# A graph message-passing kernel: splits ahead of the compare's operands, two group loads behind the third Q store, and the last iteration's fetched tiles moved to GpSimd

## The chip, the cores and the metric

One core of a Trainium2 chip. The metric is the device time of one execution in microseconds, the median of several runs. Times inside an execution are counted from the start of its span.

## What is computed

The input is `x` (3125 nodes of 128 channels), 53125 edges (`src`, `dst`, sorted by `dst`, one of them a self loop for each node) and 32 values per edge. After a layer norm and a ReLU two message steps follow, and the result is added to `x`:

```python
h = jnp.maximum(_layernorm(x, axis=-1), 0.0)
for _ in range(2):
    edge_input = concatenate([h[ei], h[ej], edge_attr], axis=-1)
    m_ij = relu(edge_input @ We1 + be1) @ We2 + be2
    h = h + segment_sum(m_ij, ej, num_segments=N)
x = x + h + bias
```

## The kernel before

**Tables.** The first matrix product is split: `h @ We1[0:128]` is a table P (`p_tab`), looked up by source, and `h @ We1[128:256]` a table Q (`q_tab`), looked up by destination. The 25 node tiles of 128 rows are worked in 7 batches (`BATCHES`, the last of one tile). TensorE makes P and then Q (`project`), ScalarE copies each batch out of its bank (`stage_table`, L390), and `q_staged` counts the Q batches. SP stores P's first five batches (L284) and all of Q (L290); ScalarE stores P's last two.

**Groups.** The edges are padded to 104 groups of 512, four tiles each. An iteration works four groups, u = 0 to 3, and a step has 26 iterations. Since the edges are sorted, one group's destinations lie in a window of 64 nodes. SP loads for each group the source indices (L251), the destination row (L255), the edge values (L260) and, behind all Q stores, the window of Q (L266). GpSimd gathers P rows by one indirect DMA per tile (L350): four tiles for u = 0 and 2, three for u = 1 and 3 (`by_dma`), 14 per iteration. It waits at each group for `sum_done` of the group four before, which frees its `gath` buffer.

**Fetched tiles.** The fourth tile of u = 1 and u = 3 is fetched on TensorE: a one-hot of the source ids (VectorE, `build_src_onehot`, L892) is multiplied with the whole table P, which is kept in SBUF as three bf16 parts (`p_parts`). The 25 matmuls (`fetch_rows`, L632, 128x384) are spread over two groups, 12 and 13 matmuls, and VectorE adds the three parts up (`join_rows`, L899). The ids are spread over the partitions by two transposes (`spread_ids`, L640). The parts come from ScalarE (`part_first`, L396, `first_parts`) and from three VectorE instructions (`split`, L872, L874, L876, `parts_ready`); in step 0 before the first iteration for batches 0 to 3, in its first groups for the rest (`SPLIT_AT`). TensorE's first fetch wants three batches in parts, its second all seven (`PARTS_FOR`).

**A group.** ScalarE makes the picks (`build_picks`, L463, L468) from the destination row. TensorE does the pre-activation (L622), after `picks_built` of its group and `sum_done` of the group two before. VectorE adds the gathered rows (`add_gathered`, L922, output `act_in`, counted by `sum_done`) and builds the message one-hot (`build_sum_onehot`, L908) against window ids that ScalarE has put into bank 2 (L435, `ids_placed`). ScalarE applies ReLU (L473), TensorE sums the messages (`sum_messages`, L652; in step 0 the degree too, L655), VectorE adds them into `msgT` (`add_messages`, L934, L936). From iteration 3 on one finished node tile per iteration is updated (`copy_tile` L479, L480; `update_tiles` L693, L694; `finish_tiles` L959; `split_tiles`), and stored as a row of the tables of the next step; two tiles are left for the end of the step (`tail_out`, L683, L684, L951).

**The order.** Each engine's program is written out by hand. VectorE's prologue waits (L1076 and on) stand ahead of `split_first(range(0, 4))`:

```python
dve.wait_ge(ids_placed, 1)
dve.wait_ge(ids_ready, 2)
dve.wait_ge(msg_zero, 1)
dve.wait_ge(q_prod, len(BATCHES))
dve.wait_ge(pool_norm_done, ...)
split_first(range(0, 4))
build_src_onehot(0, 0, 0)
```

TensorE's prologue waits for all Q batches and for `ids_placed`, transposes W2, waits for ScalarE's copy of it, folds the weights, spreads the first ids and goes into the first iteration. In step 0's last iteration (`closing`) u = 2 and 3 already fetch nothing on TensorE: the fourth tile of u = 3 is gathered by GpSimd (`whole`), and the semaphores of the fetch are moved on by `sem_inc` (L712, L982). `rows_before` gives the number of gathers that a group's semaphore must have seen. Ahead of that iteration VectorE reads three window bases into registers (`bases`, L1090). GpSimd's gathers of a step start when all of that step's P is stored.

Of the kernel before, what the change touches and what calls it, by code (L numbers as in the profile page):

```python
# [8 lines left out]
STEPS = 2  # L9
# [9 lines left out]
U = 4  # L19
ITERS = GROUPS // U  # L20
LAG = 3
FETCHES = 2
SPREAD = U // FETCHES
# [16 lines left out]
LOOP_TILES = ITERS - LAG  # L40
# [5 lines left out]
def gnn_kernel(nc, x, src_groups, dst_groups, dst_row, src_row, group_base, edge_t, we1, be1, we2, be2, bias,  # L46
# [11 lines left out]
    with ctx:  # L58
# [159 lines left out]
        def rows_before(s, i, u):  # L218

            closed = u >= SPREAD and (s > 0 or (isinstance(i, int) and i == ITERS))  # L220
            return by_dma[u] * (s * ITERS + i) + (TILES - by_dma[u]) * closed
# [7 lines left out]
        def _(sp):  # L229
# [55 lines left out]
            for b, (t0, n) in enumerate(BATCHES):  # L285
                if b == 0:
                    for u in range(2, U):
                        load_group(0, 0, u, True)
                sp.wait_ge(q_staged, b + 1)
                sp.dma_start(q_v[0][:, t0:t0 + n, :], base_tab[:, t0:t0 + n, 1, :]).then_inc(q_stored[0], 16)  # L290
# [23 lines left out]
        def _(pool):  # L314
# [50 lines left out]
            with pool.If(flag == 0):  # L365
                for s in range(STEPS):
# [6 lines left out]
                    for u in range(U):  # L373
                        windowed_group(s, ITERS - 1, u, False, whole=s < STEPS - 1 and u >= SPREAD)
            with pool.Else():
# [187 lines left out]
        def _(pe):  # L563
# [137 lines left out]
            def windowed_iteration(s, i, first, tile, first_tile=False, closing=False):  # L701
                for u in range(U):
# [3 lines left out]
                    if u == U - 1 and not closing:  # L706
                        pe.wait_ge(src_onehot_ready, U * (s * ITERS + i) + U)
                        spread_ids(i + 1)
                    if closing and s < STEPS - 1 and u >= SPREAD:
                        if u == SPREAD:  # L710
                            pe.wait_ge(rows_joined, FETCHES * (s * ITERS + i) + 1)
                            pe.sem_inc(rows_fetched, U - SPREAD)  # L712
                    elif not first or (s > 0 and u >= SPREAD):
                        fetch_rows(s, i, u)
# [85 lines left out]
        def _(dve):  # L800
# [175 lines left out]
            def windowed_iteration(s, i, first, tile, first_tile=False, last=False):  # L976
                opening = first and s == 0
                for u in range(U):
                    closing = last and s < STEPS - 1
                    if closing and SPREAD <= u + 1 < U:  # L980
                        if u == SPREAD:
                            dve.sem_inc(src_onehot_ready, U - SPREAD)  # L982
                    elif u < U - 1 and not (opening and u == 1) and not (first and s > 0 and u + 1 < SPREAD):
                        build_src_onehot(s, i, u + 1)
                    build_sum_onehot(s, i, u, opening)
                    if u >= 1 or not first:
# [9 lines left out]
                    if u == U - 1 and tile and not first_tile and s < STEPS - 1:  # L996
                        split_tiles(s, i - LAG - 1)
                    if closing and u == PE_GROUPS[-1]:
                        dve.wait_ge(rows_fetched, U * (s * ITERS + i) + U)
                        dve.sem_inc(rows_joined, 1)  # L1000
                    elif u in PE_GROUPS:
                        join_rows(s, i, PE_GROUPS.index(u))
# [73 lines left out]
            with dve.If(flag == 0):  # L1076
                dve.wait_ge(ids_placed, 1)
                dve.wait_ge(ids_ready, 2)
                dve.wait_ge(msg_zero, 1)
                dve.wait_ge(q_prod, len(BATCHES))  # L1080
                dve.wait_ge(pool_norm_done, sum(dve_share(n) < n for _, n in BATCHES))
                split_first(range(0, 4))
                build_src_onehot(0, 0, 0)
                for s in range(STEPS):
# [14 lines left out]
                    add_messages(s, bases[1], (s + 1) * GROUPS - 2, (GROUPS - 2) % U, False)  # L1099
                    if s < STEPS - 1:  # L1100
                        split_tiles(s, LOOP_TILES - 1)
                    else:
                        keep_tail(s)
                    add_messages(s, bases[2], (s + 1) * GROUPS - 1, (GROUPS - 1) % U, False)
                    if s < STEPS - 1:
                        build_src_onehot(s + 1, 0, 0)
                    if s < STEPS - 1:
# [55 lines left out]
```

## Time and profile before

| what | value |
|---|---|
| median of 3 runs | 966.67 us (966.07 to 967.14) |
| the profiled execution | 963.89 us, its span 962.1 us |
| TensorE busy | 914.5 us, 95% |
| GpSimd busy | 705.9 us, 73% |
| VectorE busy | 572.6 us, 60% |
| ScalarE busy | 447.4 us, 47% |
| granted TensorE clock, mean | 0.978 |
| chain that ended last | TensorE 49%, DMA 28%, GpSimd 9% |

The busy shares are means over two stages, step 0 (to about 498 us) and step 1. In the rows PE is TensorE, PEld its weight loads, DVE is VectorE, ACT ScalarE, POOL GpSimd, SP the DMA queue of SyncE; PEclk is the granted clock as a share of 2.4 GHz. A row of the timeline can merge several instructions ("x8"); a float32 matmul counts as two.

### The profile page before, as it was taken

Reading aid. Unit: us, or ns where it says so; the run is one execution under the profiler, and the core shown is the slowest. Engines: PE = TensorE matmul, PEld = TensorE weight load, DVE = VectorE, ACT = ScalarE, POOL = GpSimd, SP = SyncE. Lnnn points to the kernel's source line nnn. Section 1 sums busy time; section 2 is a strip of 40 time slices with the busy share of each in tenths; the row PEclk is TensorE's granted clock in tenths of the full one; section 3 lists DMA queues with packets and bytes.
Section 4 is the critical chain, followed back from the end, with each engine's and each line's share of the span. In section 5 each row is a group of like instructions: output and inputs, shape, how many; then the busy total and the mean of one; then the engine's idle time right before and its main releaser. Section 6 shows DMA issues by size and latency. Waiting matters only on the chain.

```text
span 962.1 us, 25543 instructions
## 1 busy us (share of the span) xinstructions
PE 914.5 (95%) x6555; PEld 701.3 (73%) x6555; DVE 572.6 (60%) x1285; ACT 447.4 (47%) x889; POOL 705.9 (73%) x754
## 2 busy tenths in 40 slices
PE   5799999999999999999989999999999999999997
PEld 5477777777777777777767677777777777767775
DVE  7766566566566666665655555655555556556554
ACT  5544444454354354444434444444453544444533
POOL 6777777777777777777637777777777777777774
PEclk9799999999999999999979999999999999999998
DMA  6544444444444444444424444444444444444442
GB/s 190 147 104 110 110 111 116 111 114 114 108 115 112 111 117 110 112 114 112 113 65 106 110 104 113 108 113 104 115 109 108 108 110 110 110 104 114 109 108 58
DMA packets 118470, 106.72 MB, mean 111 GB/s; under 512 B 53654, under 2 KB 86812, under 8 KB 118444
## 3 DMA queue, kind: packets, MB, share of 16 engines
q0 software_dynamic: 23328, 47.82, 20.4%
q1 hardware_dynamic: 81820, 52.42, 20.3%
q10 hardware_dynamic: 13296, 6.17, 2.2%
q8 instruction: 12, 0.20, 0.1%
q14 instruction: 14, 0.11, 0.0%
HBM read 98.11 MB, written 8.19 MB: 110 GB/s over the span
## 4 chain that ended last, share of the span: by engine, by line
PE 49%; DMA 28%; POOL 9%; issue 8%; DVE 4%; ACT 1%; DVEq 1%; SPq 0%; POOLq 0%; ACTq 0%
PE bank L632 22%; DMA gath<-p_tab,src_idx 20%; PE bank L622 10%; PE bank L652 9%; DMA src_idx<-src_groups 9%; POOL gath L350 8%; PE bank L655 2%; PE bank L693 2%; PE bank L694 1%; DVE act_in L922 1%; PE bank L573 1%; PE bank L640 1%; DVE rest L872 0%; SPq L251 0%; DVE src_onehot L892 0%
## 5 line engine op out<-in xcount | busy, mean ns | idle before, releaser
L350 POOL DMA_INDIRECT gath<-p_tab,src_idx x729 | 689.6, 946 | 244.6 <-issue 193.2
L632 PE MATMUL bank<-p_parts,src_onehot 128*128 128x384 bf16 x1300 | 235.2, 333 | 9.9 <-DVE gath L899 4.7
L632 PE MATMUL bank<-p_parts,hT 128*128 128x384 bf16 x1275 | 229.2, 331 | 2.1 <-DVE gath L899 1.4
L922 DVE TENSOR_TENSOR act_in<-bank,gath 128x512 f32<-128x512 f32 x208 | 142.3, 684 | 145.0 <-DMA gath<-p_tab,src_idx 102.8
L473 ACT ACTIVATE act_in<-act_in 128x512 f32<-128x512 f32 x208 | 129.8, 624 | 208.4 <-DVE act_in L922 204.0
L622 PEld LDWEIGHTS bank<-rhs,lhs 97*128 97x128 f32 x1664 | 215.2, 193 | 13.9 <-issue 0.8
L622 PE MATMUL bank<-rhs,lhs 97*128 97x128 f32 x1664 | 221.8, 276 | 0.0
L652 PE MATMUL bank<-onehot,act_in 128*128 128x64 f32 x1664 | 209.0, 268 | 1.7 <-DVE msgT L936 1.6
L652 PEld LDWEIGHTS bank<-onehot,act_in 128*128 128x128 f32 x1664 | 202.6, 192 | 2.2 <-issue 1.9
L632 PEld LDWEIGHTS bank<-p_parts,src_onehot 128*128 128x128 bf16 x1300 | 123.7, 101 | 93.1 <-issue 8.9
L463 ACT ACTIVATE lhs<-dst_rows,window_neg 64x512 f32<-64x512 int32 x208 | 148.2, 712 | 86.0 <-DVE tile_out L972 51.8
L632 PEld LDWEIGHTS bank<-p_parts,hT 128*128 128x128 bf16 x1275 | 121.0, 99 | 79.3 <-issue 5.4
L468 ACT ACTIVATE lhs<-lhs 64x512 f32<-64x512 f32 x208 | 131.1, 630 | 77.0 <-PE bank L655 70.1
L892 DVE TENSOR_TENSOR src_onehot<-bank,node_ids 128x1536 bf16<-128x1536 bf16 x104 | 102.6, 988 | 52.2 <-PE bank L640 40.4
L892 DVE TENSOR_TENSOR hT<-bank,node_ids 128x1536 bf16<-128x1536 bf16 x102 | 99.7, 978 | 0.1
L899 DVE TENSOR_REDUCE gath<-bank 128x128 f32<-128x384 f32 x103 | 56.9, 553 | 55.9 <-PE bank L632 50.9
L908 DVE TENSOR_TENSOR onehot<-rel,bank 128x256 f32<-128x256 f32 x208 | 84.6, 407 | 0.0
L936 DVE TENSOR_TENSOR msgT<-msgT,bank 128x64 f32 x208 | 43.8, 210 | 55.5 <-PE bank L652 23.9
L501 ACT ACTIVATE p_parts<-tile_out 128x128 f32 (+1 forms) x23 | 7.1, 309 | 119.6 <-DVE tile_out L959 119.6
L934 DVE TENSOR_TENSOR deg_one<-deg_one,bank 1x64 f32 x104 | 21.3, 205 | 48.0 <-DVE gath L899 42.3
L655 PE MATMUL bank<-ident,deg_cols 64*1 64x64 f32 x208 | 28.0, 214 | 0.0
L697 PE MATMUL bank<-w,msg_tile 128*128 128x128 f32 x46 | 11.0, 321 | 14.7 <-ACT msg_tile L480 13.6
(88 smaller groups left out, 317.9 us busy)
## 6 DMA issues: line engine op xcount, KB each, us to landing
dst_rows<-dst_row SPq DMA_DIRECT2D x208, 128.0 KB
lhs<-edge_t SPq DMA_DIRECT2D x208, 64.0 KB
gath<-p_tab,src_idx POOLq DMA_INDIRECT x729
rhs<-q_tab SPq DMA_DIRECT2D x208, 32.0 KB
src_idx<-src_groups SPq DMA_DIRECT2D x208, 2.0 KB
q_tab<-base_tab SPq DMA_DIRECT2D x6, 256.0 KB, 3.0
p_tab<-tile_out ACTq DMA_DIRECT2D x23, 64.0 KB
q_tab<-tile_out ACTq DMA_DIRECT2D x23, 64.0 KB
```

The lines of the kernel that those rows point to most:

```text
L350: nc.gpsimd.indirect_dma_start(gath[:, u, j, :], None, p_tab[s], bass.IndirectOffsetOnAxis(ap=src_idx[:, u, j:j + 1], axis=0)).then_inc(ga ...
L463: nc.scalar.activation(picks, dst_rows[:, u, :], ACT.Abs, bias=window_neg[:, bass.ds(k, 1)]).then_inc(dst_far_ready, 1)
L468: nc.scalar.activation(picks, picks, ACT.Relu, bias=1.0, scale=-1.0, accum_out=deg_cols[:, u:u + 1] if s == 0 else None).then_inc(picks_bu ...
L473: nc.scalar.activation(act_in[:, u, :, :], act_in[:, u, :, :], ACT.Relu).then_inc(relu_done, 1)
L622: last = nc.tensor.matmul(bank[PRE_BANK[u]][:, j * C:(j + 1) * C], lhs[:, u, j * P:(j + 1) * P], rhs[:, u, :], start=True, stop=True)
L632: last = nc.tensor.matmul(fetched, src_onehots[u // SPREAD][:, t, :], p_parts[s][:, t, :, :].rearrange("p k c -> p (k c)"), start=(t == 0) ...
L652: last = nc.tensor.matmul(m[:, 0:WINDOW], act_in[:, u, j, :], onehot[:, u, j, :], start=(j == 0), stop=(j == TILES - 1))
L655: last = nc.tensor.matmul(m[0:1, WINDOW:2 * WINDOW], deg_cols[:, u:u + 1], ident[0:WINDOW, 0:WINDOW], start=True, stop=True)
L892: nc.vector.tensor_tensor(src_onehots[u // SPREAD][:, t0:t1, :], src_ids[u // SPREAD].unsqueeze(1).to_broadcast([P, t1 - t0, P]), node_ids ...
L899: nc.vector.tensor_reduce(gath[:, PE_GROUPS[f], TILES - 1, :], fetched.rearrange("p (k c) -> p c k", k=PARTS), AX.X, ALU.add).then_inc(row ...
L908: nc.vector.tensor_tensor(onehot[:, u, :, :], rel[:, bass.ds(k, 1), :].rearrange("p g j -> p (g j)").unsqueeze(2) .to_broadcast([P, TILES, ...
L922: nc.vector.tensor_tensor(act_in[:, u, :, :].rearrange("p j c -> p (j c)"), bank[PRE_BANK[u]][:, :], gath[:, u, :, :].rearrange("p j c -> ...
```

## The change

Four things are moved or left out. On VectorE the waits for `ids_placed` and for the whole Q product go from ahead of the first splits to ahead of the first `build_sum_onehot`. On SP the loads of groups 2 and 3 go from ahead of the first Q store to between the third and the fourth. In the last iteration of step 0 nothing is fetched on TensorE: GpSimd gathers the fourth tile of u = 1 too, VectorE builds no source one-hot and joins nothing there, and the semaphores are moved on at u = 0. And at the end of step 0 `split_tiles` of the last looped tile goes behind the last `add_messages`.

```diff
--- before.py
+++ after.py
@@ -217,7 +217,7 @@
 
         def rows_before(s, i, u):
 
-            closed = u >= SPREAD and (s > 0 or (isinstance(i, int) and i == ITERS))
+            closed = (s > 0 or (isinstance(i, int) and i == ITERS))
             return by_dma[u] * (s * ITERS + i) + (TILES - by_dma[u]) * closed
 
         def outside_flag(eng):
@@ -283,7 +283,7 @@
                 sp.wait_ge(p_staged, b + 1)
                 sp.dma_start(p_v[0][:, t0:t0 + n, :], base_tab[:, t0:t0 + n, 0, :]).then_inc(p_stored[0], 16)
             for b, (t0, n) in enumerate(BATCHES):
-                if b == 0:
+                if b == 3:
                     for u in range(2, U):
                         load_group(0, 0, u, True)
                 sp.wait_ge(q_staged, b + 1)
@@ -371,7 +371,7 @@
                         for u in range(U):
                             windowed_group(s, i, u, False)
                     for u in range(U):
-                        windowed_group(s, ITERS - 1, u, False, whole=s < STEPS - 1 and u >= SPREAD)
+                        windowed_group(s, ITERS - 1, u, False, whole=s < STEPS - 1)
             with pool.Else():
                 pool.wait_ge(q_staged, len(BATCHES))
                 nc.gpsimd.iota(all_nodes[:, :], pattern=[[1, NP]], base=0, channel_multiplier=0,
@@ -706,10 +706,10 @@
                     if u == U - 1 and not closing:
                         pe.wait_ge(src_onehot_ready, U * (s * ITERS + i) + U)
                         spread_ids(i + 1)
-                    if closing and s < STEPS - 1 and u >= SPREAD:
-                        if u == SPREAD:
-                            pe.wait_ge(rows_joined, FETCHES * (s * ITERS + i) + 1)
-                            pe.sem_inc(rows_fetched, U - SPREAD)
+                    if closing and s < STEPS - 1:
+                        if u == 0:
+                            pe.wait_ge(rows_joined, FETCHES * (s * ITERS + i))
+                            pe.sem_inc(rows_fetched, U)
                     elif not first or (s > 0 and u >= SPREAD):
                         fetch_rows(s, i, u)
                     pre_activation(s, i, u, first and s == 0)
@@ -977,11 +977,15 @@
                 opening = first and s == 0
                 for u in range(U):
                     closing = last and s < STEPS - 1
-                    if closing and SPREAD <= u + 1 < U:
-                        if u == SPREAD:
-                            dve.sem_inc(src_onehot_ready, U - SPREAD)
+                    if closing and u < U - 1:
+                        if u == 0:
+                            dve.wait_ge(rows_fetched, U * (s * ITERS + i) + U)
+                            dve.sem_inc(src_onehot_ready, U - 1)
                     elif u < U - 1 and not (opening and u == 1) and not (first and s > 0 and u + 1 < SPREAD):
                         build_src_onehot(s, i, u + 1)
+                    if opening and u == 0:
+                        dve.wait_ge(ids_placed, 1)
+                        dve.wait_ge(q_prod, len(BATCHES))
                     build_sum_onehot(s, i, u, opening)
                     if u >= 1 or not first:
                         seq = s * GROUPS + i * U + u - 1
@@ -995,9 +999,9 @@
                         build_src_onehot(s, i + 1, 0)
                     if u == U - 1 and tile and not first_tile and s < STEPS - 1:
                         split_tiles(s, i - LAG - 1)
-                    if closing and u == PE_GROUPS[-1]:
-                        dve.wait_ge(rows_fetched, U * (s * ITERS + i) + U)
-                        dve.sem_inc(rows_joined, 1)
+                    if closing and u in PE_GROUPS:
+                        if u == PE_GROUPS[-1]:
+                            dve.sem_inc(rows_joined, FETCHES)
                     elif u in PE_GROUPS:
                         join_rows(s, i, PE_GROUPS.index(u))
                     if opening and u == 3:
@@ -1074,10 +1078,8 @@
 
             flag = outside_flag(dve)
             with dve.If(flag == 0):
-                dve.wait_ge(ids_placed, 1)
                 dve.wait_ge(ids_ready, 2)
                 dve.wait_ge(msg_zero, 1)
-                dve.wait_ge(q_prod, len(BATCHES))
                 dve.wait_ge(pool_norm_done, sum(dve_share(n) < n for _, n in BATCHES))
                 split_first(range(0, 4))
                 build_src_onehot(0, 0, 0)
@@ -1097,12 +1099,11 @@
                     add_gathered(s, s * GROUPS + GROUPS - 1, rows_before(s, ITERS, U - 1), U - 1, False)
                     add_messages(s, bases[0], (s + 1) * GROUPS - 3, (GROUPS - 3) % U, False)
                     add_messages(s, bases[1], (s + 1) * GROUPS - 2, (GROUPS - 2) % U, False)
-                    if s < STEPS - 1:
-                        split_tiles(s, LOOP_TILES - 1)
-                    else:
+                    if s == STEPS - 1:
                         keep_tail(s)
                     add_messages(s, bases[2], (s + 1) * GROUPS - 1, (GROUPS - 1) % U, False)
                     if s < STEPS - 1:
+                        split_tiles(s, LOOP_TILES - 1)
                         build_src_onehot(s + 1, 0, 0)
                     if s < STEPS - 1:
                         finish_tiles(s, LOOP_TILES, n=TAIL_TILES)
```

## Rows read from the trace of the kernel before

**Rows 1.** The chain of waits, end of step 0: start us, us, what.

```profile
475.48 2.06 PE bank L632 x12
...
479.47 2.22 PE bank L632 x13
...
483.62 1.09 PE bank L622 x8
...
485.55 0.20 PE bank L655 x2
```

**Rows 2.** The timeline of the opening, all engines: start, us, engine, line, operation.

```profile
19.48 0.51 SPq L251 DMA_DIRECT2D src_idx<-src_groups  x1
...
21.77 0.61 ACT L396 ACTIVATE p_parts<-base_tab 128x512 bf16<-128x512 f32 x1
...
22.89 5.99 SPq L290 DMA_DIRECT2D q_tab<-base_tab  x7
...
28.55 0.69 DVE L872 TENSOR_TENSOR rest<-base_tab,p_parts 128x512 f32<-128x512 f32 x1 [7.39 <-ACT bank L435]
...
32.24 4.20 SPq L266 DMA_DIRECT2D rhs<-q_tab  x4
...
34.62 2.02 PE L622 MATMUL bank<-rhs,lhs 97*128 97x128 f32 x8
...
36.29 1.88 DVE L892 TENSOR_TENSOR src_onehot<-bank,node_ids 128x1536 bf16<-128x1536 bf16 x2
...
37.39 4.00 PE L632 MATMUL bank<-p_parts,src_onehot 128*128 128x384 bf16 x12 [0.74 <-DVE src_onehot L892]
...
41.18 1.67 PE L622 MATMUL bank<-rhs,lhs 97*128 97x128 f32 x8
...
44.09 2.29 PE L632 MATMUL bank<-p_parts,src_onehot 128*128 128x384 bf16 x13 [1.24 <-DVE p_parts L876]
```

**Rows 3.** The timeline, end of step 0 and ends of step 1's gathers; in brackets: idle before.

```profile
475.57 0.42 DVE L959 TENSOR_TENSOR tile_out<-bank,base_tab 128x256 f32<-128x256 f32 x1 [0.16 <-issue]
...
477.62 1.02 DVE L892 TENSOR_TENSOR src_onehot<-bank,node_ids 128x1664 bf16<-128x1664 bf16 x1 [1.62 <-PE bank L632]
...
478.63 0.19 ACT L468 ACTIVATION_READ_ACCUMULATOR lhs<-lhs 64x1 f32 x1
...
478.89 0.68 DVE L922 TENSOR_TENSOR act_in<-bank,gath 128x512 f32<-128x512 f32 x1
...
480.38 0.94 POOL L350 DMA_INDIRECT gath<-p_tab,src_idx  x1 [2.02 <-DVE act_in L922]
...
484.12 0.94 POOL L350 DMA_INDIRECT gath<-p_tab,src_idx  x1 [0.30 <-issue]
...
492.57 0.49 PE L683 MATMUL bank<-w,msgT 128*128 128x128 f32 x2 [0.89 <-DVE msgT L936]
...
495.26 0.42 DVE L951 TENSOR_TENSOR tail_out<-bank,base_tab 128x256 f32<-128x256 f32 x1 [1.88 <-PE bank L684]
...
498.41 0.94 POOL L350 DMA_INDIRECT gath<-p_tab,src_idx  x1 [13.35 <-DMA p_tab<-tail_out]
...
951.93 0.94 POOL L350 DMA_INDIRECT gath<-p_tab,src_idx  x1 [0.30 <-issue]
```

**Rows 4.** The timeline of TensorE at two waits in step 1.

```profile
563.76 0.46 PE L697 MATMUL bank<-w,msg_tile 128*128 128x128 f32 x2 [1.09 <-ACT deg_tile L479]
...
564.69 3.96 PE L632 MATMUL bank<-p_parts,hT 128*128 128x384 bf16 x13
...
825.76 0.49 PE L697 MATMUL bank<-w,msg_tile 128*128 128x128 f32 x2 [0.84 <-ACT msg_tile L480]
...
826.72 2.28 PE L632 MATMUL bank<-p_parts,hT 128*128 128x384 bf16 x13
```

**Rows 5.** Stretches of core 0: us, busy per engine, PEclk, DMA share, GB/s.

```profile
493.00:498.00 5.00, 5.00 (x15) 3.47 (x14) 0.80 (x2) 0.42 (x1) 0.00 (x0) 0.50 0.08 26
...
564.80:568.00 3.20, 3.20 (x12) 1.51 (x11) 1.45 (x2) 0.72 (x2) 2.59 (x3) 0.50 0.40 109
```


## The prediction

> **What bounds the kernel now.** I read the chain of waits first. In step 0 it is TensorE from the first row fetch to the last group: fetches of 12 and 13 matmuls (L632) between pairs of a pre-activation (L622) and a message sum (L652, L655), with no gap [rows 1]. Step 1 is another stage: GpSimd's gathers there run back to back, from 498.41 to 951.93, 363 steps of 1.25 us [rows 3]. So what shortens step 0 shifts all of step 1, and nothing inside step 1 moves. Then I read the two ends of step 0 in the timeline. In the opening VectorE sits until 28.55, when ScalarE has written the window ids, and its splits then make TensorE wait twice: 37.39 and 44.09 [rows 2]. In the last iteration TensorE does not wait at all. Last I looked at the granted clock, since the change takes work from TensorE [rows 4, 5].
>
> **Opening, VectorE.** The waits for the ids and for the Q product go from ahead of the splits to ahead of the first message one-hot. The splits then start when ScalarE has made the first bf16 part (21.77 plus 0.61, 22.4) instead of at 28.55. Four of them took 7.74 us (28.55 to 36.29), so they end near 30.2, 6 us earlier. Most of that is not worth anything: the next instruction, the source one-hot, needs the ids that TensorE spreads just ahead of its pre-activation at 34.62. The one-hot starts near 34.7 instead of 36.29. From 36.29 to the second fetch at 44.09 VectorE's own work ran; moved whole, it would let that fetch start at 42.5, 1.6 us earlier [rows 2].
>
> **Opening, SP.** The six loads of groups 2 and 3 took SP 3.4 us (19.48 to 22.89) ahead of the Q stores; SP then mostly waited for ScalarE, which stages a Q batch each microsecond. Moved behind the third store (about 25.4) they keep SP until 28.8, and four stores of about 0.5 us follow: the last is issued near 30.8, not 28.9. The window loads wait for all Q stores; they began at 32.24. They start 0.9 us later if the queue only has to catch up, 1.9 later at worst. Window 0 was there for the pre-activation at 34.62, so it takes at most 2.4 us. Pre-activation 0 then moves to about 35.5 (bounds 34.6 and 36.6). Behind it stand 2.0, 3.8 and 1.7 us (starts 34.62, 37.39, 41.18), so TensorE is at the second fetch near 43.0 (42.5 to 44.1). **Opening: -1.2 us, bounds 0 and -1.6** [rows 2]. The loads themselves are wanted after 35 and are there. P's stores share the queue with less, so GpSimd's first gather may come 1 us earlier. That is worth nothing: in step 0 it waits 2.02 us for VectorE at group 3 anyway [rows 3].
>
> **Last iteration of step 0.** TensorE drops both remaining fetches, 2.06 + 2.22 = 4.28 us [rows 1]. VectorE drops a one-hot and a join. GpSimd gets one gather more, 1.25 us. Two semaphore increments and one wait for events long past are added: nothing. What is late next? TensorE starts at 475.48 with a pre-activation and a sum, a pair of 2.13 us (483.62 to 485.75), and is done at 477.6. Pre-activation 101 wants act_in of group 99. VectorE leaves its loop at 476.0 and starts again at 477.62, behind three base reads that stay. Without the one-hot (0.94) act_in starts at 477.95 and ends at 478.6. The picks of ScalarE are ready at 478.8. So TensorE stands still from 477.6 to 478.9, **1.3 us where there was no wait** [rows 1, 3]. Of its 16.2 us to 491.68 (492.57 less 0.89) 4.3 go, 1.3 come for this wait, about 0.5 for a tile copy behind ScalarE's picks, and 0.4 for pre-activations that no longer hide behind a fetch (1.09 against 0.89). It would end at 489.5: -2.2 us, if TensorE keeps its speed. GpSimd covers this barely. It was done with group 2 at 478.36; with one gather more, group 3's four start at 479.9 instead of 480.38, the last starts at 483.7 and lands about 3 us later, and act_in and ReLU end near 488.0, against 488.4 where the last sum wants them [rows 3].
>
> **The clock.** Twice the row fetch is shown at both levels. 12 matmuls take 4.00 us early on at half clock (1.2 GHz) against 2.06 at full (2.4 GHz), a factor of 1.94; 13 take 3.96 against 2.28, a factor of 1.74 [rows 1, 2, 4]. What brings it down: in step 1 TensorE does a pre-activation and a sum, waits 1.09 us, and the fetch at 564.69 then runs at 0.50. After a wait of 0.84 us at 825.76 it does not [rows 4, 5]. At the end of step 0 two sums and a wait of 0.89 are enough: from 493 on the clock is 0.50 [rows 3, 5]. In step 1 a fall ends while fetches run. After this change the 1.3 us wait stands between pre-activations and sums, and no fetch comes before step 1. I take it that the clock falls near 480 and stays down: 9.0 us of work become 15.7 at 1.74 (17.5 at 1.94), and the end moves from 489.5 to 495.7. That is +4.0 against 491.68 (bounds: +3.1, with a fall at 481.2 and 1.74; +5.7). The first tail matmul, still fast at 492.57, adds 0.2. **Last iteration: +4.2.** The Trainium skill (TensorE: Matmul & The Clock Gate, Part 1: The HAM clock gate) says that the throttled state is the default and activity releases it; by that rule this case holds, and without it the time would be that of the second case.
>
> **Split moved behind the last add.** Three instructions, about 0.9 us, go from before the last sum, where VectorE waited for TensorE, to before tail_out, where it waited 1.88 us [rows 3]: nothing either way. Without this cover it would cost 0.9.
>
> **Sum.** -1.2 + 4.2 = +3.0. The profiled execution took 963.89 us (span 962.1), so it becomes 966.9; the median of the runs, 966.67, stands 2.8 above it, and its forecast is **969.7 us**. Own range of this case: 968.2 to 972.6.
>
> **Rivals.** *The clock holds.* For it: waits of 0.84 us, and most in step 1, do not bring it down, and the wait here could fall to either side of what decides. Then -1.2 - 2.2: **963.3 us**, faster. This is the other side; the mechanism is the length of one wait (VectorE's three base reads and ScalarE's picks), and it decides between the 0.84 us that left the clock up and the 1.09 us that did not [rows 4]. Against it: 1.3 us is past both.
> *The sums do not slow.* Their 8 instructions take 0.84 us (484.71 to 485.55, [rows 1]) for 64 columns each, so they may be bound by loading the weights. If only pre-activations and the tile update slow, 3.4 us become about 6, and closing gain and loss cancel: -1.2, **965.5 us**, no change. The Trainium skill (same page, LDWEIGHTS (loading the stationary operand)) gives a load time by columns without the clock in it. The sum would by that page be the 965.5 too. I give it little, since the fetches slow by their full factor.
> *Q stores too late.* The windows slip by 1.9 us, the opening brings 0, the clock holds: -2.2, **964.5 us**.
> *The extra gather binds.* Group 103's rows land 1 us later than I have it, the closing gives 1.1, the clock holds: -2.3, **964.4 us**.
>
> **Chances.** Clock falls 0.50; clock holds 0.31; sums not slowed 0.10; Q stores late 0.05; gather binds 0.04. A measurement can tell 0.2% (1.9 us) from no change. Slower by more: 0.50. Within: 0.10. Faster by more: 0.31 + 0.05 + 0.04 = 0.40. Both signs hold weight, so the range is wide: 962.6 to 972.2 leaves out the ends of both main cases, less than 2 in 10.
>
> **What would show it.** First split at 22.4; source one-hot at 34.7; window loads at 33.1 or later; second fetch at 42.5 to 43.1. No L632 between 475 and step 1. A TensorE wait of about 1.3 us behind the first pair of the last iteration. Then the one row that decides: the granted clock from there to the end of step 0. If it reads 1.00 and the step ends 3.4 us earlier, the forecast is wrong in that step and the second case is right. Step 1 must keep its 453.5 us of gathers; if that length changes, my reading that it only shifts is wrong.

## The result and the profile after

| | before | after |
|---|---|---|
| median | 966.73 us (966.07 to 967.26, 7 runs) | 969.03 us (968.60 to 970.00, 7 runs) |
| ratio | 1 | 1.0025 [1.0015, 1.0034] |
| profiled execution | 963.89 us, span 962.1 | 969.03 us, span 967.2 |
| mean granted clock | 0.978 | 0.968 |

The kernel became 0.25% slower. In the profiles the difference is 5.1 us, in the medians 2.3, since the profiled execution of before lies 2.8 us under its median and that of after on it. Why before has such executions is half of the story, and e8 below takes it up.

**The opening after** (timeline, all engines: start, us, engine, line, operation, idle before it):

```profile
21.63 0.14 DVE L865 TENSOR_SCALAR outside<-bank 1x1 int32<-1x1 f32 x1 [0.28 <-PE bank L609]
...
23.28 0.69 DVE L872 TENSOR_TENSOR rest<-base_tab,p_parts 128x512 f32<-128x512 f32 x1 [1.51 <-ACT p_parts L396]
23.34 2.38 SPq L290 DMA_DIRECT2D q_tab<-base_tab  x3
...
29.12 2.21 SPq L290 DMA_DIRECT2D q_tab<-base_tab  x4
...
35.19 1.89 DVE L892 TENSOR_TENSOR src_onehot<-bank,node_ids 128x1536 bf16<-128x1536 bf16 x2 [4.07 <-PE bank L640]
...
35.55 4.20 SPq L266 DMA_DIRECT2D rhs<-q_tab  x4
```

TensorE in the same stretch:

```profile
37.74 2.08 PE L622 MATMUL bank<-rhs,lhs 97*128 97x128 f32 x8 [2.59 <-DMA rhs<-q_tab]
39.61 4.05 PE L632 MATMUL bank<-p_parts,src_onehot 128*128 128x384 bf16 x12
43.45 1.43 PE L622 MATMUL bank<-rhs,lhs 97*128 97x128 f32 x8
44.72 2.28 PE L632 MATMUL bank<-p_parts,src_onehot 128*128 128x384 bf16 x13
46.83 1.06 PE L622 MATMUL bank<-rhs,lhs 97*128 97x128 f32 x8
```

The splits start 5.3 us earlier than in [rows 2], and the source one-hot 1.1. The two waits of TensorE for VectorE, 0.74 and 1.24 us ahead of the fetches [rows 2], are gone. In their place there is one of 2.59 us for the first window of Q, and the first fetch still runs at half clock (4.05 us). The prologue up to L865, ahead of anything that was changed, took 21.63 us here and 21.01 in the profile of before; it varied between 21.0 and 22.4 over thirteen profiles. Counted from L865, the second fetch starts at 23.1 us in both traces. In this execution the opening gave nothing.

**The end of step 0 after**, from the timeline:

```profile
476.04 1.16 PE L622 MATMUL bank<-rhs,lhs 97*128 97x128 f32 x8
...
476.92 0.97 PEld L652 LDWEIGHTS bank<-onehot,act_in 128*128 128x128 f32 x8
...
477.03 1.00 PE L652 MATMUL bank<-onehot,act_in 128*128 128x64 f32 x8
...
479.54 1.13 PE L622 MATMUL bank<-rhs,lhs 97*128 97x128 f32 x8 [1.30 <-ACT lhs L468]
...
481.96 2.08 PE L622 MATMUL bank<-rhs,lhs 97*128 97x128 f32 x8
...
483.63 1.83 PEld L652 LDWEIGHTS bank<-onehot,act_in 128*128 128x128 f32 x8
...
483.84 1.81 PE L652 MATMUL bank<-onehot,act_in 128*128 128x64 f32 x8
...
484.46 0.94 POOL L350 DMA_INDIRECT gath<-p_tab,src_idx  x1 [0.30 <-issue]
...
496.30 0.37 PE L655 MATMUL bank<-ident,deg_cols 64*1 64x64 f32 x2
...
497.20 0.80 PE L683 MATMUL bank<-w,msgT 128*128 128x128 f32 x2 [0.53 <-DVE msgT L936]
...
500.20 0.42 DVE L951 TENSOR_TENSOR tail_out<-bank,base_tab 128x256 f32<-128x256 f32 x1 [1.40 <-PE bank L684]
...
503.35 0.94 POOL L350 DMA_INDIRECT gath<-p_tab,src_idx  x1 [17.95 <-DMA p_tab<-tail_out]
```

The same stretch in windows (busy time of PE, its weight loads, DVE, ACT, POOL; then the granted clock, DMA share, GB/s):

```profile
475.00:480.00 5.00, 3.70 (x33) 3.29 (x32) 2.40 (x9) 2.32 (x6) 3.78 (x5) 1.00 0.48 121
480.00:485.00 5.00, 5.00 (x30) 4.67 (x30) 3.34 (x10) 4.90 (x13) 3.78 (x5) 0.61 0.48 133
485.00:490.00 5.00, 5.00 (x18) 3.37 (x18) 1.50 (x5) 1.32 (x3) 0.40 (x1) 0.50 0.25 52
...
495.00:500.00 5.00, 4.47 (x17) 3.26 (x16) 1.93 (x6) 0.00 (x0) 0.00 (x0) 0.50 0.01 2
...
510.00:515.00 5.00, 4.56 (x34) 3.42 (x33) 2.87 (x5) 1.87 (x3) 3.78 (x5) 1.00 0.37 109
```

One wait of 1.30 us, for ScalarE's picks, then a pair at full speed, and from the next pair on everything takes nearly twice as long: eight matmuls of a sum 1.81 us after 1.00, a pre-activation 2.08 after 1.16. The clock is at 0.50 (1.2 GHz) from just behind 481 until step 1's fetches have run for some us, and TensorE is busy in nearly all of that time (5.00 of 5.00 us from 485 to 490). The tail's first matmul comes at 497.20 instead of 492.57, step 1's first gather at 503.35 instead of 498.41 [rows 3]. The last gather is at 957.10: 453.75 us of gathers, 453.52 before.

**Where the time is, in all profiles.** Five instructions cut a span into stages: VectorE's L865, the third pre-activation, the first L683, and GpSimd's first and last gather of step 1. "Opening" is L865 to the third pre-activation, "loop" from there to the first L683 (the last iteration is its only part that differs), "turn" from there to the first gather of step 1, "gathers" from there to the last gather, "end" from there to the end of the span. All in us, each from one execution; the labels are those of the experiments below.

| kernel | L865 | opening | loop | turn | gathers | end |
|---|---|---|---|---|---|---|
| before | 21.01 | 25.20 | 446.36 | 5.84 | 453.52 | 10.13 |
| before again (e8) | 21.51 | 27.22 | 447.03 | 4.99 | 453.27 | 10.87 |
| loads alone (e3) | 21.87 | 25.04 | 446.36 | 5.13 | 453.41 | 10.95 |
| waits alone (e4) | 22.31 | 23.75 | 446.36 | 5.76 | 453.53 | 10.43 |
| closing undone (e1) | 21.81 | 23.61 | 446.00 | 5.87 | 453.87 | 10.35 |
| closing alone (e2) | 22.35 | 26.90 | 451.17 | 6.17 | 453.40 | 10.75 |
| **after** | 21.63 | 25.20 | 450.37 | 6.15 | 453.75 | 10.10 |
| no extra gather (e7) | 21.64 | 24.78 | 450.71 | 6.15 | 453.76 | 10.21 |
| 4 fillers (e9) | 21.50 | 24.40 | 444.90 | 6.15 | 454.05 | 10.76 |
| 8 fillers (e5) | 21.48 | 24.71 | 444.51 | 6.16 | 453.86 | 10.90 |
| 8 fillers, loads back (e6) | 22.15 | 23.75 | 447.17 | 6.15 | 453.77 | 10.78 |
| 8 fillers, tail (e10) | 21.95 | 25.14 | 445.12 | 4.82 | 453.57 | 9.82 |
| 8 fillers, opening (e11) | 22.33 | 22.97 | 444.97 | 6.16 | 453.58 | 10.72 |

Loop and turn together, which is what the last iteration can change, are 451.9 us in the mean of the five profiles with before's last iteration (451.5 to 452.2), 456.9 in the three with the changed one and no fillers, and 450.9 in e5, e9 and e11.

### The profile page after: what moved, and what is told of

It is laid out like the page before. It is cut to its first block, busy times and chain, and to the rows that moved or that the text cites. A ratio compares the mean times of both kernels' runs of the same rounds, so it can differ in the third digit from the quotient of the medians.

```text
span 967.2 us, 25466 instructions
## 1 busy us (share of the span) xinstructions
PE 917.4 (95%) x6530; PEld 705.0 (73%) x6530; DVE 571.6 (59%) x1283; ACT 447.7 (46%) x889; POOL 707.4 (73%) x755
## 3 DMA queue, kind: packets, MB, share of 16 engines
q10 hardware_dynamic: 13296, 6.17, 2.2%
## 4 chain that ended last, share of the span: by engine, by line
PE 48%; DMA 29%; POOL 9%; issue 8%; DVE 3%; SPq 2%; ACT 1%; DVEq 1%; POOLq 0%; ACTq 0%
PE bank L632 22%; DMA gath<-p_tab,src_idx 20%; PE bank L622 10%; PE bank L652 9%; POOL gath L350 8%; DMA src_idx<-src_groups 8%; PE bank L655 2%; PE bank L693 2%; PE bank L694 2%; DVE act_in L922 1%; PE bank L640 1%; SPq L251 1%; PE bank L573 1%; DMA q_tab<-base_tab 0%; DVEq L927 0%
## 5 line engine op out<-in xcount | busy, mean ns | idle before, releaser
L632 PE MATMUL bank<-p_parts,src_onehot 128*128 128x384 bf16 x1275 | 229.3, 331 | 6.9 <-DVE gath L899 3.5
L652 PE MATMUL bank<-onehot,act_in 128*128 128x64 f32 x1664 | 212.5, 271 | 1.6 <-ACT act_in L473 1.1
L652 PEld LDWEIGHTS bank<-onehot,act_in 128*128 128x128 f32 x1664 | 206.2, 195 | 2.2 <-issue 2.0
L632 PEld LDWEIGHTS bank<-p_parts,src_onehot 128*128 128x128 bf16 x1275 | 121.5, 100 | 86.5 <-issue 7.0
L892 DVE TENSOR_TENSOR src_onehot<-bank,node_ids 128x1536 bf16<-128x1536 bf16 (+1 forms) x103 | 101.6, 988 | 54.3 <-PE bank L640 40.3
```

Source lines behind the costliest of these rows:

```text
L632: last = nc.tensor.matmul(fetched, src_onehots[u // SPREAD][:, t, :], p_parts[s][:, t, :, :].rearrange("p k c -> p (k c)"), start=(t == 0) ...
L652: last = nc.tensor.matmul(m[:, 0:WINDOW], act_in[:, u, j, :], onehot[:, u, j, :], start=(j == 0), stop=(j == TILES - 1))
L892: nc.vector.tensor_tensor(src_onehots[u // SPREAD][:, t0:t1, :], src_ids[u // SPREAD].unsqueeze(1).to_broadcast([P, t1 - t0, P]), node_ids ...
```

## Experiments

The theory: the wait in the last iteration brings the clock down, and that costs what the dropped fetches save and 4 us more; the opening gives a little. The rivals: the extra gather or the shape of the last iteration costs the time by itself, or the later Q stores do. ("Closing" in the names of the runs is step 0's last iteration.)

### The parts apart

**e1, closing undone.** After, with the five edits of the last iteration taken back:

```diff
-            closed = (s > 0 or (isinstance(i, int) and i == ITERS))
+            closed = u >= SPREAD and (s > 0 or (isinstance(i, int) and i == ITERS))
...
-                        windowed_group(s, ITERS - 1, u, False, whole=s < STEPS - 1)
+                        windowed_group(s, ITERS - 1, u, False, whole=s < STEPS - 1 and u >= SPREAD)
...
-                    if closing and s < STEPS - 1:
+                    if closing and s < STEPS - 1 and u >= SPREAD:
...
-                    if closing and u < U - 1:
+                    if closing and SPREAD <= u + 1 < U:
...
-                    if closing and u in PE_GROUPS:
+                    if closing and u == PE_GROUPS[-1]:
```

> The changed kernel with the last iteration of step 0 as it was before (12 and 13 fetch matmuls, 14 gathers, the join); opening and split stay changed. Theory (the clock fell behind the 1.3 us wait of the last iteration and this is the whole loss; the opening gives nothing, as pre-activation 0 waits for window 0 until 37.7): the time goes back to that of the kernel before, 966.7 us within 0.7, and the granted clock is 1.00 until behind the last sum of step 0. Rival (the opening itself costs, by the late Q stores): it stays above 967.5.

Measured: 964.0 us (961.14 to 964.67), ratio 0.9974 [0.9963, 0.9985]. The last iteration is worth +5.0 us to after (964.0 to 969.03), the same as in the sum of loop and turn above. What is left of the change gains 2.7 us: this expectation, that the opening gives nothing, missed, and so did the forecast for the opening, which had 1.6 at most.

**e2, closing alone.** Before, with those five edits as the change makes them.

> The kernel before with only the last iteration of step 0 changed (nothing fetched on TensorE there, one gather more). Theory: the clock falls to 0.50 within the last iteration, the step ends some 4 us later, 969 to 971 us. Rival (the loss needs the changed opening): 964.5 us, the clock holds.

Measured: 972.04 us (971.0 to 972.93), ratio 1.0055 [1.0043, 1.0068]: +5.4 us, a little above what was expected. The same wait of 1.31 us stands ahead of the second pair and the clock is down from 482.7. In the loop column it costs 4.8 us, in after and e7 4.0 and 4.4 (against 446.36). The split of the last looped tile is in its old place here and moved in after, and the turn is the same, 6.17 and 6.15 us; so it is in before and e1, 5.84 and 5.87.

**e3, loads alone, and e4, waits alone.** Before with one edit each:

```diff
-                if b == 0:
+                if b == 3:
                     for u in range(2, U):
```

```diff
-                dve.wait_ge(ids_placed, 1)
                 dve.wait_ge(ids_ready, 2)
                 dve.wait_ge(msg_zero, 1)
-                dve.wait_ge(q_prod, len(BATCHES))
...
+                    if opening and u == 0:
+                        dve.wait_ge(ids_placed, 1)
+                        dve.wait_ge(q_prod, len(BATCHES))
                     build_sum_onehot(s, i, u, opening)
```

> The kernel before with only the loads of groups 2 and 3 moved behind the third Q store. Theory: the window loads start near 35, 3 us late, and pre-activation 0 near 37.5 instead of 34.6; the second fetch, which stood behind VectorE with 1.24 us to spare, starts 0.5 to 1.8 us later: 967.2 to 968.5 us. Rival (the queue catches up, windows 0.9 us late): the second fetch is where it was, 966.7 us within 0.5.

> The kernel before with only VectorE's two waits moved behind the splits. Theory: window loads at 32.2 as before, source one-hot at 34.8, second fetch 1.4 to 1.6 us earlier, so 965.2 us within 0.5. Rival (something else holds the second fetch, or VectorE's earlier splits slow ScalarE's staging): 966.7 us.

Measured: loads alone 964.32 us (963.71 to 965.40), ratio 0.9976 [0.9967, 0.9985]; waits alone 964.51 us (963.03 to 965.71), ratio 0.9977 [0.9968, 0.9987]. The first is a miss: later loads were to cost time, and they gained 2.3 us. Each part gains nearly what both together do (e1), so the two do not add up, and may well remove the same thing.

**e8, before once more.** The unchanged kernel in a second profiled execution, since the first one lay 2.8 us under the median.

> The kernel before once more, to see a second execution's trace. Its profiled execution took 963.9 us, its others 966.7. Theory: in most executions TensorE's wait for VectorE's parts ahead of the second fetch (1.24 us in the profile at hand, 1.94 us in the run with the last iteration alone) brings the clock down a second time at about 45 us, which costs 1.7 us there; that is what the moved waits or the moved loads take away. If this execution is above 966, its trace should show 0.50 behind 45 us; if it does not, the 2.8 us lie elsewhere (the prologue, whose lengths differ by up to 1.3 us).

It took 966.8 us, span 964.9, so this one is a typical execution. TensorE in its opening:

```profile
37.89 2.11 PE L632 MATMUL bank<-p_parts,src_onehot 128*128 128x384 bf16 x12 [1.04 <-DVE src_onehot L892]
39.84 1.06 PE L622 MATMUL bank<-rhs,lhs 97*128 97x128 f32 x8
44.60 4.34 PE L632 MATMUL bank<-p_parts,src_onehot 128*128 128x384 bf16 x13 [3.70 <-DVE p_parts L876]
48.73 1.74 PE L622 MATMUL bank<-rhs,lhs 97*128 97x128 f32 x8
```

Its windows:

```profile
39.00:41.00 2.00, 1.89 (x15) 1.42 (x12) 1.83 (x5) 0.00 (x0) 1.57 (x2) 1.00 0.61 147
41.00:43.00 2.00, 0.00 (x0) 0.00 (x0) 1.93 (x4) 0.00 (x0) 1.51 (x2) 1.00 0.26 62
43.00:45.00 2.00, 0.40 (x2) 0.24 (x3) 1.93 (x6) 1.24 (x2) 1.60 (x2) 0.58 0.56 167
45.00:47.00 2.00, 2.00 (x8) 0.96 (x7) 0.41 (x1) 0.72 (x2) 1.49 (x2) 0.50 0.48 106
```

and the second fetch in e2, whose opening is that of before too:

```profile
45.45 3.97 PE L632 MATMUL bank<-p_parts,src_onehot 128*128 128x384 bf16 x13 [1.94 <-DVE p_parts L876]
```

In e8 the clock comes back early, the first fetch runs at full speed, TensorE then waits 3.70 us for VectorE's parts, and the clock falls a second time, for the second fetch (4.34 us where the profile of before has 2.29 [rows 2]). In e2 the first fetch is slow, as in before (3.87 us), and the clock still falls again for the second. The opening is 27.22 and 26.90 us in these two executions and 25.20 in the profile that the prediction was made on: it showed the one without the second fall. With the loads alone moved, TensorE comes to the first fetch later, stays at half clock through it and arrives at the second without a wait; with the waits alone moved, the parts are there earlier. In neither profile is there a second fall (e4 waits 2.54 us there and keeps its clock); the openings are 25.04 and 23.75 us. A second fall stands in two of three profiles with before's opening and in none of the ten with a changed one. That it is what both edits remove rests on this count; why a longer wait in e4 did not bring it is not known.

**e7, no extra gather.** After without the first two edits of the last iteration: the fourth tile of group 101 (u = 1) is neither fetched nor gathered, so 128 edges are computed from the rows of P that an earlier group left in the buffer.

> The changed kernel without the extra gather: the fourth tile of u = 1 in step 0's last iteration is neither gathered nor fetched, so 128 edges are computed with stale rows of P. Theory: GpSimd has time in hand once TensorE is slow, so this changes nothing: 969.0 us within 1, the clock falls as in the changed kernel. Rival (the extra gather holds the last group): 1 us or more faster.

Measured: 969.22 us (968.5 to 971.07), ratio 1.0032 [1.0021, 1.0042], after's time. With TensorE at half clock the gather on GpSimd costs nothing that these runs tell.

### The wait filled

**e5, 8 fillers, and e9, 4 fillers.** After, with matmuls in the wait that write a bank nobody reads any more:

```diff
                             pe.sem_inc(rows_fetched, U)
+                        if u == 1:
+                            for t in range(8):
+                                nc.tensor.matmul(fetched, p_parts[s][:, t, 0, :],
+                                                 p_parts[s][:, t, :, :].rearrange("p k c -> p (k c)"),
+                                                 start=(t == 0), stop=(t == 8 - 1))
```

> The changed kernel with eight 128x384 bf16 matmuls more, of data that nothing reads, on TensorE in the last iteration of step 0, between the first sum and pre-activation 101, where it stood still for 1.30 us. At 0.163 us each they fill the wait and delay nothing. Theory (the fall of the clock is the loss): the clock stays at 1.00 up to the last sum, the step's end comes 6 us earlier than in the changed kernel, total 962 to 963.5 us. Rival (the loss is waits for ScalarE, VectorE and the extra gather, and the clock beside the point): 969 us or more.

> The changed kernel with four of the idle matmuls instead of eight: they fill 0.65 of the 1.30 us, so TensorE stands still for 0.65 us. Theory: waits of 0.84 us left the clock up and 1.09 us did not, so 0.65 us holds it at this place: about the time with eight, 963 to 965 us. Rival (only a filled wait holds it): 967 us or more.

Measured: e5 963.44 us (960.57 to 965.18), ratio 0.9968 [0.9954, 0.9982]; e9 964.92 us (962.33 to 966.04), ratio 0.9981 [0.9971, 0.9990]. Work was added to the engine that bounds the stage, and 5.6 us went. TensorE in e5, with one row each of GpSimd and VectorE:

```profile
477.53 1.47 PE L715 MATMUL bank<-p_parts 128*128 128x384 bf16 x8
478.91 1.13 PE L622 MATMUL bank<-rhs,lhs 97*128 97x128 f32 x8
...
481.00 1.16 PE L622 MATMUL bank<-rhs,lhs 97*128 97x128 f32 x8
482.00 1.00 PE L652 MATMUL bank<-onehot,act_in 128*128 128x64 f32 x8
...
483.72 0.67 PE L693 MATMUL bank<-w,msg_tile 128*128 128x256 f32 x2 [0.52 <-ACT msg_tile L480]
...
483.82 0.94 POOL L350 DMA_INDIRECT gath<-p_tab,src_idx  x1 [0.30 <-issue]
...
487.44 0.69 DVE L927 TENSOR_TENSOR act_in<-bank,gath 128x512 f32<-128x512 f32 x1 [1.97 <-DMA gath<-p_tab,src_idx]
...
488.89 1.08 PE L652 MATMUL bank<-onehot,act_in 128*128 128x64 f32 x8 [0.30 <-ACT act_in L473]
489.90 0.27 PE L655 MATMUL bank<-ident,deg_cols 64*1 64x64 f32 x2
490.70 0.80 PE L683 MATMUL bank<-w,msgT 128*128 128x128 f32 x2 [0.53 <-DVE msgT L941]
```

and its windows:

```profile
480.00:485.00 5.00, 4.48 (x34) 3.41 (x32) 3.78 (x13) 4.91 (x13) 3.78 (x4) 1.00 0.43 130
485.00:490.00 5.00, 4.70 (x41) 4.09 (x40) 1.70 (x6) 1.31 (x3) 0.00 (x0) 1.00 0.34 80
```

The last work before the tail ends at 490.17; from 481.00 it takes 9.17 us, of which 0.82 are waits, so 8.35 of work. In after the same work runs from 481.96 to 496.67, 14.71 us without a wait: a factor of 1.76. With 4 fillers a wait of 0.56 us is left and the profile still shows the clock up. That e9 is 1.5 us slower in the median is not explained: the profiled execution is its third fastest of ten (963.59 us).

With the clock up, the extra gather is no longer free. The last of GpSimd's gathers starts at 483.82, VectorE waits 1.97 us for its rows, and TensorE waits 0.30 us for the last ReLU in e5, 0.65 in e9 and 0.67 in e11. In before, VectorE waited there for TensorE. So GpSimd ends last now, and e7 says nothing of this case: no run has the clock up and the extra gather left out.

The fillers do two things at once: they end the wait, and they put matmuls of the fetch's shape back into a stretch that had lost them. No run separates the two, so whether it is the wait or the missing fetches that brings the clock down is not shown. In before, which has no wait there but the 0.89 us at the end of the work, the clock stayed at 1.00 for 11.3 us behind the last fetch; with the wait it fell 6.1 to 7.0 us behind it (after, e2, e7); in e5 it fell 11.2 us behind the last filler.

**e6, 8 fillers with the loads back** ahead of the Q stores, to see what the loads' place is worth in the new kernel.

> The same eight matmuls, and the loads of groups 2 and 3 back ahead of the first Q store; VectorE's waits stay moved. Theory: pre-activation 0 loses its wait of 2.6 us for the window, but VectorE's parts are ready only near 1.6 us earlier than before, so the second fetch comes no earlier than in the best case of the changed opening: 962 to 963.5 us, at most 0.7 below the kernel with the eight matmuls alone. Rival (the late windows cost): 1.5 us or more below it.

Measured: 963.64 us (961.25 to 965.59), ratio 0.9970 [0.9961, 0.9979]: as e5. Once the waits are moved, the place of the loads makes no difference that these runs tell. Its profile, which is its slowest execution, shows one source of the spread: the clock fell after all, near 485.5, 6.8 us behind the last filler. The waits ahead of it are those of e5 (0.54 us against 0.52), so the length of the waits does not tell the two apart.

```profile
483.51 0.67 PE L693 MATMUL bank<-w,msg_tile 128*128 128x256 f32 x2 [0.54 <-ACT msg_tile L480]
...
484.73 1.39 PE L622 MATMUL bank<-rhs,lhs 97*128 97x128 f32 x8
485.91 1.81 PE L652 MATMUL bank<-onehot,act_in 128*128 128x64 f32 x8
```

**e10 and e11: more fillers.** e5 with three of the same matmuls behind `spread_ids(ITERS)` and five behind step 0's last sum (e10); e5 with seven fp32 matmuls ahead of the fold of W2, five behind the spreading of the first ids and six bf16 ones ahead of the wait for the parts in the opening (e11). The edits of e10, without the eight of e5:

```diff
+            def filler(s, n, into=bank[7], wide=False):
+
+                for t in range(n):
...
+                        nc.tensor.matmul(into[:, 0:PARTS * C], p_parts[s][:, t, 0, :],
+                                         p_parts[s][:, t, :, :].rearrange("p k c -> p (k c)"), start=True, stop=True)
...
                         spread_ids(ITERS)
+                        filler(s, 3)
...
                     sum_messages(s, s * GROUPS + GROUPS - 1, (GROUPS - 1) % U, False)
+                    if s < STEPS - 1:
+                        filler(s, 5)
```

> The kernel with eight idle matmuls and eight more at the end of step 0: three between the ids' transposes and the last sum, five behind it, ahead of the wait for the last add. They cost 0.2 us where ScalarE's ReLU makes TensorE wait 0.30, and 0.3 us behind the last sum (0.8 us into a wait of 0.5). Theory: the clock falls one stretch later, the tail's four matmul pairs ahead of the store take 1.4 instead of 2.8 us: 0.5 to 1 us faster than with eight, 962.5 us. Rival (the tail falls to half clock all the same): equal or 0.5 us slower, 963.5 to 964.

> The kernel with eight idle matmuls, and idle matmuls in the opening's three waits of TensorE: seven float32 ones in the 3.1 us ahead of the weights' fold, five in the 2.6 us ahead of pre-activation 0, six bf16 ones ahead of the wait for VectorE's parts. Theory: the clock stays at 1.00 through the opening; the second fetch then starts when VectorE's parts are there, near 43.0, not between 43.3 and 44.7, and never finds TensorE slow: 962.5 us, 0.5 to 1 us below the kernel with eight. Rival (fillers run past the waits and delay the ids): 964 or more.

Measured: e10 961.62 us (961.0 to 962.25, 5 runs), ratio 0.9947 [0.9933, 0.9960], the best version and faster than both kernels; e11 963.71 us (962.08 to 965.35), ratio 0.9969 [0.9960, 0.9979], no better than e5. The tail in e10:

```profile
491.38 0.99 PE L644 MATMUL bank<-p_parts 128*128 128x384 bf16 x5
492.21 0.38 PE L693 MATMUL bank<-w,msgT 128*128 128x128 f32 x2
...
493.87 0.42 DVE L969 TENSOR_TENSOR tail_out<-bank,base_tab 128x256 f32<-128x256 f32 x1 [0.29 <-PE bank L694]
```

The tail's matmuls take 0.38 to 0.49 us instead of 0.80, and the turn 4.82 instead of 6.16. The loop is 0.6 longer for the fillers, so 0.7 of the median's 1.8 us are shown in the trace. Its five executions also lie within 1.3 us of each other where e5's nine spread over 4.6, at mean clocks of 0.978 to 0.981. That fits a clock that now holds each time, but there is a trace of only one execution of each. In e11 the clock is up through the whole opening, and the opening is 22.97 us instead of 24.71; the median does not show it. This one stays open.

## Why the prediction was right, and where it missed

The direction, the place and nearly the size came out as the likeliest case had them, 969.7 us forecast and 969.03 measured. But two terms were wrong, and it was luck that they offset each other.

**Last iteration: right.** The wait is 1.30 us where 1.3 was forecast, for ScalarE's picks, as forecast. The clock fell near 481, not 480. The end of TensorE's work, 496.67, is 496.05 when the 0.62 us of the longer prologue are taken off, against 495.7; the first gather of step 1 moved 4.3 us by the same count, against +4.2. The forecast factor of 1.74 was measured as 1.76. The mean of the loop column over after, e2 and e7 is 450.75, +4.4; with the turn it is +5.0, against the +4.2 that was forecast. What brought the clock down, the wait that the forecast named or the missing fetches, is left open by the runs.

**"The clock holds" as the alternative: the stretch was right, the total by luck.** With the wait filled the kernel takes 963.44 us, against 963.3 of that rival. One execution's trace has the work ahead of the tail end at 490.17, or 489.7 with its prologue's 0.47 taken off, where the forecast had 489.5. The gain of the dropped fetches at a held clock is 1.85 us in the loop (446.36 to 444.51), fillers included, against 2.2. But the turn gets longer, since TensorE reaches the tail with its clock already down (6.16 us against 4.99 to 5.87), and over loop and turn 1.0 us is left. In the medians e5 is 2.9 us below the before of its own runs and e1, which keeps the fetches, 2.7: nearly all of e5's gain is the opening, which the rival had at 1.2, and that the dropped fetches gain anything is not shown by these two. The rival also took the length of the one wait to decide, between 0.84 and 1.09 us. The traces do not bear this out: the clock fell near the wait of 0.89 us at the end of before [rows 3, 5], it fell in e6 with no wait above 0.54 us in that stretch, and it held through 2.54 us in e4's opening.

**The rival "the sums do not slow": wrong.** In the rows above the eight weight loads of a sum take 1.83 us at half clock and 0.97 at full, its matmuls 1.81 and 1.00. The Trainium skill (TensorE: Matmul & The Clock Gate, LDWEIGHTS (loading the stationary operand)) has a load time that depends on columns alone; this trace disagrees, and the measurement decides. Its other rule (Part 1: The HAM clock gate), that the throttled state is the default and activity releases it, fits only in its first half: nothing between 481 and step 1 brought the clock back, although TensorE was busy for 5.00 of 5.00 us from 485 to 490.

**Opening: the term that was mis-sized, twice.** Forecast was -1.2 us with bounds of 0 and -1.6. In the trace the window loads were to start 0.9 us later, 1.9 at worst. They started at 35.55, that is 2.7 later than 32.24 with the prologue taken off. The last Q store was issued 1.8 later, as worked out, but the step "SP only has to catch up" left out the store's landing, which the windows wait for. In the chain of waits of after it is

```profile
30.78 4.00 DMA q_tab<-base_tab
```

where the same store took 3.2 us in before. Over all profiles, counted from L865, the window loads start 2.4 us later in the mean with the loads moved (2.0 at least), so the bound of 1.9 was too low in every one of them. So the first pre-activation came at 37.1 by before's count, outside the bounds of 34.6 and 36.6, and the gain in the trace was 0. In the runs, on the other hand, the opening gained 2.7 us (e1). Over the openings of all profiles: 26.4 us mean of three with before's opening, 24.6 mean of six with the change's. That is 1.8, and it is of the size of the second fall of the clock (2.0 us between the two profiles of before), which the prediction's profile did not have and the forecast did not price; the other 0.9 is not found in the stages.

**Median and profile.** The forecast carried the 2.8 us between profile and median over to the new kernel. After's profiled execution is its median, so they were not to be carried: of the 2.8 us between the two profiles of before 2.0 lie in the opening, in the second fall, and the rest in the prologue and the end. That the forecast came out near the mark is luck, two errors of about the same size: the trace gave 5.1 instead of 3.0 (0.6 of it in the prologue, ahead of the change), and the offset 0 instead of 2.8.

**Costs set at nothing: right for this kernel.** The split behind the last add hides as said: tail_out still waits for TensorE, 1.40 us, with it moved, and 1.88 before [rows 3]; in e10, whose tail runs at full clock, 0.29 us of this cover are left. The extra gather costs nothing at half clock (e7), with GpSimd's last gather of the step at 484.46. With the clock held, the forecast had its rows 0.4 us ahead of the last sum, and in e5, e9 and e11 TensorE waited 0.30 to 0.67 us for them: the rival "the extra gather binds" came true in part, below its price of 1.1 us. Step 1 only shifts: 453.3 to 454.1 us of gathers in all thirteen profiles.

## What to carry to other kernels

Work taken from the engine that bounds a stage can cost time if it leaves a short wait ahead of a stretch with no fetches in it: price the stretch behind it at both levels of the granted clock, and before giving up the edit try to fill the wait with matmuls that nobody reads, which turned +2.3 us into -2.9, and into -5.1 with the tail filled too. Compare the result with the parts that do not need the edit: 2.7 of the 2.9 us came without it. And before a profile is used for a sum, ask how far its execution lies from the median: most of the 2.8 us here were a mechanism of its own, and a second profile of the unchanged kernel showed it.

## What the runs showed of the hardware

- Nothing in the profiles ties the second fall in the opening to the length of the wait alone: the clock fell with waits of 3.70 and 1.94 us ahead of the second fetch (e8, e2), and did not with 1.24 (before) and 2.54 us (e4).
- The same kernel, on the same chip, gets another history of the clock from one execution to the next: e5's nine runs go from 960.57 to 965.18 us, at mean clocks between 0.983 and 0.972.
- Nor does a fall stand at a fixed place behind a wait: behind the wait of 0.89 us at the end of step 0 it came 0.4 us later in before, 1.5 in e8 (0.90 us) and 1.4 in e3, and in e5 the clock was down from 490.2, as the wait of 0.53 us there began.
- A busy TensorE alone did not bring the clock back: in after it was busy for 5.00 of 5.00 us from 485 to 490 at 0.50.
- The last store of Q, 64 KB, landed 3.1 to 3.5 us after its issue in the five profiles with the loads in their old place and 3.4 to 4.0 in the eight with the loads between the stores.
